# A vision-transformer layer in fp32 on one core: tiles 0 and 1 embedded together, part by part, with new engine orders

## The chip, the core and the metric

One core of a Trainium2 chip runs the whole kernel. The metric is the device time of one execution in microseconds (us), lower is better. A core has five engines that run side by side, each through its own list of instructions: TensorE (PE, with its weight load PEld), VectorE (DVE), ScalarE (ACT), GpSimd (POOL) and SyncE (SP), which here only issues DMA transfers. They wait for one another through semaphores. Matmul results go to PSUM, eight banks of 128 x 512 fp32; everything else that is on the chip lies in SBUF.

## The reference

The input is 32 images of 3 x 96 x 96 pixels. Patches of 16 x 16 give 36 tokens of 768 pixels for each image, 1152 tokens in all. All in fp32:

```python
h = patches @ W.T + b                       # 768 pixels -> 256
# causal self-attention, 16 heads of 16, 36 tokens for each image
n = layernorm(h)
q, k, v = n @ Wq.T + bq, n @ Wk.T + bk, n @ Wv.T + bv
a = softmax(where(causal, q @ k.T / sqrt(16), -inf)) @ v
h = h + a @ Wo.T + bo
# feed-forward with a shift of one token
n = layernorm(h)
n_prev = n shifted by one token within its image, zeros first
xr, xk = mu_r * n + (1 - mu_r) * n_prev, mu_k * n + (1 - mu_k) * n_prev
h = h + sigmoid(xr @ W_r.T) * (square(relu(xk @ W_k.T)) @ W_v.T)
```

## The kernel before

The 1152 tokens form nine tiles of 128 rows. Tiles 0 to 7 hold the first 32 tokens of four images each, tile 8 the last 4 tokens of all 32 images (the "rest"). The groups 0 to 7 of the attention are the tiles 0 to 7; the rest tokens have steps of their own (`rest_score` and so on).

A tile t passes through these pieces. PE: `embed` (six products over 128 pixels each). DVE: `h1` (bank plus `tok_bias`), `stats1`, `moments1`. POOL: `rstd1` (two instructions). DVE: `norm1` into one of two `normed` buffers. PE: `t1` (two transposes, which need the identity matrix in `const`). ACT: `y1` (the copy to SBUF). Then PE makes `v` for each tile, and `q` and `k` for each pair of tiles and each half c of the 256 features; ACT copies them out. `km` (DVE) and `km_last` (ACT) spread the keys by head. For each group g: PE `score`, DVE `scores` (row maximum, difference), ACT `exp`, DVE `sums`, PE `transpose`, ACT `probs`, PE `attend`, DVE `shares`, PE `turn`, ACT `attention`, PE `o`, DVE `o`. v goes through DRAM: SP stores it (`v_out`) and loads it in another layout (`v_in` with four transfers for a group, `rest_v_in` with two for a tile). The second half repeats the normalisation (`t2`, `y2`), mixes with the token before (`scale` on ACT, `sum` on DVE) and has the products `fk`, `r` and `fv` with their pieces on ACT, DVE and POOL.

Which piece comes when on each engine is written out by hand: `PLAN` gives every piece of a kind its place in the engine's list (the piece 0 of the kind first), and `order(engine)` sorts the pieces by place. `PLAN["banks"]` says in which PSUM bank each piece's result lies. `claim` makes PE wait, before it writes a bank, until whatever the bank held before has been read. `score` always uses banks 0 and 1.

SP's list starts with all the loads: for n = 0, 1, 2 the part n of the embedding's weights (256 KB) and the part n of tile 0's pixels (128 KB); then tile 1's pixels in one transfer of 384 KB, the bias (128 KB, the same row for each partition), `const` (184 KB), tile 2's pixels, and so on. PE starts with 17 products of zeros; `embed(0)` then waits for each part by itself. The order of PE in the kernel before is embed 0, 1, 2, t1 0, embed 3, t1 1, t1 2, v 0, 1, 2, t1 3, k and q of the first tiles, v 3, score 0, and so on; the embeddings of tiles 4 to 8 stand between scores and attends, the last at place 48 of 132.

## Time and profile before

| what | before |
|---|---|
| time, median of 3 runs (lowest to highest) | 119.47 us (118.77 to 119.97) |
| the profiled execution's own time | 119.8 us |
| its span, first to last instruction | 118.0 us |
| PE busy | 110.4 us, 94% of the span |
| DVE, ACT, POOL busy | 70.3, 59.0, 34.3 us |
| instructions | 3465 |
| DMA | 12.62 MB |
| granted clock of PE, mean | 1.000 |

The span is what the profile sees; the time of the same execution is 1.8 us longer. Busy times are sums over an engine's instructions; PE's instructions overlap their neighbours a little, so that the start of one to the start of the next says more about its rate than its own duration does.

### The profile page before, as it was taken

Reading aid. Unit: us, or ns where it says so; the run is one execution under the profiler, and the core shown is the slowest. Engines: PE = TensorE matmul, PEld = TensorE weight load, DVE = VectorE, ACT = ScalarE, POOL = GpSimd, SP = SyncE. Lnnn points to the kernel's source line nnn. Section 1 sums busy time; section 2 is a strip of 40 time slices with the busy share of each in tenths; the row PEclk is TensorE's granted clock in tenths of the full one; section 3 lists DMA queues with packets and bytes.
Section 4 is the critical chain, followed back from the end, with each engine's and each line's share of the span. In section 5 each row is a group of like instructions: output and inputs, shape, how many; then the busy total and the mean of one; then the engine's idle time right before and its main releaser. Section 6 shows DMA issues by size and latency. Waiting matters only on the chain.

```text
span 118.0 us, 3465 instructions
## 1 busy us (share of the span) xinstructions
PE 110.4 (94%) x1351; PEld 90.8 (77%) x1351; DVE 70.3 (60%) x162; ACT 59.0 (50%) x151; POOL 34.3 (29%) x61
## 2 busy tenths in 40 slices
PE   6877999999999999999999999869999999999990
PEld 4547888887778888877788888657878888888870
DVE  4703656214988971235795648969596967179052
ACT  4000014594923425590265867918614988996410
POOL 8500445600002344000446174002205641034040
DMA  3899999722556101324420250331000002002113
GB/s 102 251 268 294 409 384 391 276 52 55 144 158 143 45 3 55 90 88 134 115 68 0 69 154 6 44 39 16 9 0 6 0 5 86 0 0 94 47 44 133
DMA packets 13385, 12.62 MB, mean 107 GB/s; under 512 B 5688, under 2 KB 11064, under 8 KB 13368
## 3 DMA queue, kind: packets, MB, share of 16 engines
q1 hardware_dynamic: 13368, 12.39, 34.7%
q8 instruction: 11, 0.18, 0.7%
q14 instruction: 6, 0.05, 0.1%
HBM read 10.02 MB, written 2.36 MB: 105 GB/s over the span
## 4 chain that ended last, share of the span: by engine, by line
PE 88%; DMA 5%; SPq 2%; issue 2%; DVE 1%
PE psum L736 47%; PE psum L748 18%; DMA pix<-patches 5%; PE psum L800 4%; PE psum L754 4%; PE psum L790 4%; PE psum L779 3%; PE psum L810 2%; PE psum L850 2%; PE psum L769 2%; PE psum L827 1%; SPq L337 1%; SPq L335 1%; PE psum L838 1%; PE psum L865 1%
## 5 line engine op out<-in xcount | busy, mean ns | idle before, releaser
L748 PE MATMUL psum<-tok_w,pix 128*128 128x256 f32 x108 | 25.2, 383 | 1.9 <-DMA pix<-patches 1.9
L748 PEld LDWEIGHTS psum<-tok_w,pix 128*128 128x128 f32 x108 | 19.6, 190 | 5.6 <-DMA pix<-patches 1.5
L528 POOL TENSOR_SCALAR var_eps<-moments 128x1 f32<-128x1 f32 x18 | 4.2, 236 | 58.3 <-DVE moments L566 58.3
L736 PE MATMUL psum<-w,y 128*128 128x256 f32 x72 | 17.9, 382 | 0.0
L736 PE MATMUL psum<-y,w 128*128 128x256 f32 (+1 forms) x80 | 17.7, 364 | 0.0
L736 PEld LDWEIGHTS psum<-y,w 128*128 128x128 f32 x80 | 13.7, 190 | 2.4 <-issue 0.4
L736 PEld LDWEIGHTS psum<-w,y 128*128 128x128 f32 x72 | 12.9, 190 | 2.0 <-issue 0.4
L393 ACT ACTIVATE y<-psum 128x256 f32<-128x256 f32 x9 | 3.3, 381 | 19.2 <-PE psum L754 19.1
L531 POOL TENSOR_TENSOR rstd<-var_eps,power 128x1 f32<-128x1 f32 x18 | 10.4, 575 | 1.5
L690 DVE SCALAR_TENSOR_TENSOR mixed<-y,one_less_mu,mixed 128x256 f32<-128x256 f32 (+1 forms) x20 | 9.1, 498 | 2.6 <-ACT mixed L493 2.6
L576 DVE TENSOR_SCALAR normed<-h,moments,rstd 128x256 f32<-128x256 f32 x18 | 7.4, 417 | 4.7 <-POOL rstd L531 2.8
L620 DVE TENSOR_REDUCE row_max<-psum 128x16 f32<-128x512 f32 x8 | 5.4, 676 | 6.9 <-PE psum L779 6.9
L612 DVE TENSOR_TENSOR km<-kT,const 128x1024 f32<-128x1024 f32 x4 | 4.9, 1225 | 7.7 <-ACT kT L412 7.6
L587 DVE TENSOR_TENSOR h<-psum,tok_bias 128x256 f32<-128x256 f32 x9 | 3.7, 417 | 9.1 <-DMA tok_bias<-b_tok 5.3
L736 PE MATMUL psum<-w,mixed 128*128 128x256 f32 x36 | 8.7, 382 | 0.0
L560 POOL TENSOR_TENSOR h<-gate,h 128x256 f32<-128x256 f32 x7 | 5.3, 759 | 11.5 <-DVE gate L697 11.2
L493 ACT ACTIVATE mixed<-y,cols 128x256 f32<-128x256 f32 (+1 forms) x20 | 8.6, 485 | 0.1
L736 PE MATMUL psum<-mixed,w 128*128 128x256 f32 (+1 forms) x40 | 8.6, 362 | 0.0
L736 PE MATMUL psum<-w,keys_sq 128*128 128x256 f32 x36 | 8.4, 379 | 0.0
L445 ACT ACTIVATE pT<-psum 128x512 f32<-128x512 f32 x8 | 4.8, 595 | 6.4 <-PE psum L790 6.3
L545 POOL TENSOR_TENSOR h<-h,o_bias 128x256 f32<-128x256 f32 x9 | 6.5, 730 | 4.9 <-DVE normed L576 4.9
L736 PEld LDWEIGHTS psum<-mixed,w 128*128 128x128 f32 x40 | 6.9, 190 | 1.1 <-ACT pT L445 0.2
(74 smaller groups left out, 176.8 us busy)
## 6 DMA issues: line engine op xcount, KB each, us to landing
pix<-patches SPq DMA_DIRECT2D x8, 384.0 KB, 7.0
v_rest<-v_far SPq DMA_DIRECT2D x18, 128.0 KB
v_far<-v_near SPq DMA_DIRECT2D x9, 128.0 KB, 3.0
out<-h SPq DMA_DIRECT2D x9, 128.0 KB, 1.7
vb<-v_far SPq DMA_DIRECT2D x32, 32.0 KB, 1.8
tok_w<-w_tok SPq DMA_DIRECT2D x3, 256.0 KB, 4.0
pix<-patches SPq DMA_DIRECT2D x3, 128.0 KB, 4.1
w<-w_k SPq DMA_DIRECT2D x1, 256.0 KB, 6.7
```

Of the source, the lines that this page charges most:

```text
L445: nc.scalar.activation(pT[:, g % 2], home("transpose", g).rearrange("p (s n) -> p s n", s=SETS), ACT.Copy).then_inc(pT_ready, 1)
L493: nc.scalar.activation(mixed[:, u % 2, which, c, 0:mix_size(u)].rearrange("p (b q) -> p b q", q=n), y2[:, c, batches, 1 + q.start:1 + q.st ...
L531: nc.gpsimd.tensor_tensor(rstd[:, which, t:t + 1], var_eps[:, which, t:t + 1], power[:], ALU.pow).then_inc(rstd_ready[which], 1)
L545: nc.gpsimd.tensor_tensor(h[:, t], h[:, t], o_bias[:], ALU.add).then_inc(resid_ready, 1)
L560: nc.gpsimd.tensor_tensor(h[:, t], gate[:, t % GATE_RING], h[:, t], ALU.add).then_inc(final_ready, 1)
L576: nc.vector.tensor_scalar(normed[:, which, t % 2], h[:, t], moments[:, which, t, 0:1], rstd[:, which, t:t + 1], ALU.subtract, ALU.mult).th ...
L612: nc.vector.tensor_tensor(km[:, u % KM_RING, 0], kT[:, 0, u * n:(u + 1) * n, 0:HEADQ].unsqueeze(2) .to_broadcast([P, n, QUAD, HEADQ]), qua ...
L620: nc.vector.tensor_reduce(row_max[:, g % 2], main_scores, AX.X, ALU.max).then_inc(max_ready, 1)
L690: last = nc.vector.scalar_tensor_tensor(here, y2[:, c, batches, q], one_less_mu[:, which, c:c + 1], here, ALU.mult, ALU.add)
L736: last = nc.tensor.matmul(result, stationary(f), moving(f), start=f == 0, stop=f == FC - 1)
L748: last = nc.tensor.matmul(b[:, 0:DIM], pix[:, t, c], tok_w[:, c], start=c == 0, stop=c == PC - 1)
L754: last = nc.tensor.transpose(b[:, c * P:(c + 1) * P], normed[:, which, t % 2, c * P:(c + 1) * P], ident)
```

## The change

SP's list: beside the part n of tile 0's pixels, the part n of tile 1's pixels is now a transfer of 128 KB of its own, so that nine transfers (weights, tile 0, tile 1, three times) stand first. The bias follows as the tenth, then tile 2, `const`, tile 3, the weights of k, the columns of biases, tile 4, and so on.

PE's list: a new function `embed_first_two` claims two banks and multiplies, for each part, first tile 0's pixels and then tile 1's, each as its transfer has landed. All nine embeddings now stand in the first 15 places. The first places are embed 0 and 1, embed 2, t1 0, t1 1, embed 3, 4, t1 2, embed 5, t1 3, embed 6, t1 4, embed 7, t1 5, embed 8, t1 6, v 0. From place 41 on: score 3, k 2 (both halves), v 6, 7, 8, k 3, score 4, k 3, transpose 0, k 4, score 5, k 4, attend 0, transpose 1, 2, 3, score 6, turn 0, transpose 4, attend 1, score 7, attend 2, turn 1, attend 3, transpose 5, o 0, turn 2, o 1, turn 3, attend 4, rest_score, attend 5. ACT, DVE, POOL, SP and the banks get new places to match. The same pieces run with the same shapes; only the first loads are cut otherwise.

The diff, without the places of GpSimd and most banks:

```diff
--- before.py
+++ after.py
@@ -67,98 +67,98 @@
 
 PLAN = {
     "scalar": {
-                "y1": [0, 1, 2, 6, 23, 27, 31, 41, 47],
-                "v": [3, 4, 5, 14, 26, 32, 36, 45, 52],
-                "k": [7, 8, 15, 17, 33, 34, 46, 48, 53, 54],
-                "km_last": [9, 18, 35, 49],
-                "q": [10, 11, 12, 13, 29, 30, 43, 44, 50, 51],
-                "exp": [16, 19, 22, 25, 38, 42, 56, 61],
-                "probs": [20, 21, 24, 28, 40, 55, 59, 65],
-                "attention": [37, 39, 57, 58, 73, 74, 76, 77],
-                "y2": [60, 62, 79, 80, 85, 86, 98, 100, 105],
-                "scale": [63, 64, 81, 83, 88, 90, 102, 104, 106, 107],
-                "rest_exp": [66],
-                "fk": [67, 68, 87, 89, 95, 97, 108, 109, 112, 113],
-                "square": [69, 70, 92, 94, 96, 99, 110, 111, 117, 118],
-                "rest_probs": [71, 72],
-                "r": [75, 82, 91, 93, 101, 103, 114, 115, 116],
-                "rest_tokens": [78],
-                "rest_attention": [84],
+                "y1": [0, 1, 2, 3, 4, 5, 6, 8, 12],
+                "v": [7, 9, 10, 15, 16, 17, 37, 38, 39],
+                "k": [11, 13, 20, 21, 34, 35, 40, 41, 51, 57],
+                "km_last": [14, 22, 36, 44],
+                "q": [18, 19, 24, 26, 27, 28, 29, 30, 31, 32],
+                "exp": [23, 25, 33, 42, 45, 48, 53, 58],
+                "probs": [43, 46, 47, 50, 52, 55, 60, 61],
+                "attention": [49, 54, 56, 59, 66, 69, 82, 84],
+                "rest_exp": [62],
+                "y2": [63, 67, 72, 74, 85, 86, 94, 100, 105],
+                "rest_probs": [64, 65],
+                "scale": [68, 70, 80, 83, 87, 92, 101, 103, 107, 114],
+                "rest_tokens": [71],
+                "fk": [73, 76, 88, 93, 96, 102, 106, 108, 113, 115],
+                "square": [75, 78, 90, 95, 97, 104, 109, 111, 116, 117],
+                "rest_attention": [77],
+                "r": [79, 81, 89, 91, 98, 99, 110, 112, 118],
     },
...
     "vector": {
-                "h1": [0, 4, 8, 13, 23, 29, 37, 43, 48],
-                "stats1": [1, 6, 9, 14, 25, 31, 38, 44, 50],
-                "moments1": [2, 7, 10, 15, 27, 33, 39, 46, 52],
-                "constants": [3],
-                "norm1": [5, 11, 12, 16, 30, 36, 40, 49, 56],
-                "km": [17, 19, 41, 62],
-                "scores": [18, 20, 24, 32, 45, 51, 65, 68],
-                "sums": [21, 22, 28, 35, 47, 55, 67, 71],
-                "shares": [26, 34, 42, 53, 66, 69, 80, 81],
-                "o": [54, 57, 70, 72, 89, 90, 95, 97, 110],
-                "stats2": [58, 59, 73, 82, 91, 92, 96, 101, 112],
-                "moments2": [60, 61, 77, 83, 93, 94, 99, 102, 113],
-                "norm2": [63, 64, 79, 88, 98, 100, 104, 106, 114],
-                "sum": [74, 76, 103, 105, 109, 111, 115, 118, 119, 121],
-                "rest_scores": [75],
-                "rest_sums": [78],
-                "rest_mask": [84, 85, 86, 87],
-                "fv": [107, 108, 116, 117, 120, 122, 123, 124, 126],
+                "h1": [0, 2, 8, 12, 16, 20, 24, 29, 33],
+                "stats1": [1, 4, 10, 14, 18, 22, 26, 30, 34],
+                "moments1": [3, 5, 11, 15, 19, 23, 27, 31, 35],
+                "norm1": [6, 7, 13, 17, 21, 25, 28, 32, 36],
+                "constants": [9],
+                "km": [37, 39, 45, 47],
+                "scores": [38, 40, 43, 44, 46, 48, 51, 55],
+                "sums": [41, 42, 50, 53, 58, 65, 91, 94],
+                "shares": [49, 52, 54, 56, 61, 69, 93, 96],
+                "o": [57, 59, 70, 72, 82, 84, 100, 106, 110],
+                "stats2": [60, 62, 73, 74, 86, 87, 102, 107, 112],
+                "moments2": [63, 64, 79, 80, 89, 90, 103, 108, 113],
+                "norm2": [66, 68, 83, 85, 92, 95, 105, 111, 114],
+                "rest_scores": [67],
+                "rest_sums": [71],
+                "rest_mask": [75, 76, 77, 78],
+                "sum": [81, 88, 97, 99, 104, 109, 115, 118, 119, 120],
+                "fv": [98, 101, 116, 117, 121, 122, 123, 124, 126],
                 "late_out": [125, 127],
     },
     "tensor": {
-                "embed": [0, 1, 2, 4, 23, 27, 32, 46, 48],
-                "t1": [3, 5, 6, 10, 30, 34, 39, 53, 59],
-                "v": [7, 8, 9, 17, 33, 40, 43, 57, 64],
-                "k": [11, 12, 19, 20, 41, 42, 58, 60, 65, 67],
-                "q": [13, 14, 15, 16, 37, 38, 55, 56, 62, 63],
-                "score": [18, 21, 24, 28, 47, 49, 66, 73],
-                "transpose": [22, 26, 31, 36, 51, 68, 75, 80],
-                "attend": [25, 29, 35, 44, 61, 74, 79, 83],
-                "turn": [45, 50, 69, 70, 86, 87, 93, 94],
-                "o": [52, 54, 76, 77, 91, 92, 96, 97, 108],
-                "t2": [71, 72, 98, 99, 101, 103, 113, 114, 117],
-                "rest_score": [78],
-                "fk": [81, 82, 106, 107, 111, 112, 121, 122, 123, 124],
-                "rest_transpose": [84, 85],
-                "r": [88, 100, 109, 110, 115, 116, 125, 126, 127],
-                "rest_attend": [89, 90],
-                "rest_select": [95],
-                "fv": [102, 105, 118, 119, 120, 128, 129, 130, 131],
-                "rest_turn": [104],
+                "embed": [0, 1, 2, 5, 6, 8, 10, 12, 14],
+                "t1": [3, 4, 7, 9, 11, 13, 15, 17, 21],
+                "v": [16, 18, 19, 23, 24, 25, 44, 45, 46],
+                "k": [20, 22, 28, 30, 42, 43, 47, 49, 51, 53],
+                "q": [26, 27, 31, 33, 34, 35, 36, 38, 39, 40],
+                "score": [29, 32, 37, 41, 48, 52, 58, 62],
+                "transpose": [50, 55, 56, 57, 60, 66, 74, 75],
+                "attend": [54, 61, 63, 65, 71, 73, 86, 87],
+                "turn": [59, 64, 68, 70, 82, 85, 99, 102],
+                "o": [67, 69, 77, 78, 88, 89, 104, 108, 111],
+                "rest_score": [72],
+                "t2": [76, 81, 91, 93, 98, 103, 110, 115, 117],
+                "rest_transpose": [79, 80],
+                "rest_attend": [83, 84],
+                "rest_select": [90],
+                "fk": [92, 94, 105, 109, 112, 116, 120, 121, 124, 125],
+                "rest_turn": [95],
+                "r": [96, 97, 106, 107, 113, 114, 122, 123, 128],
+                "fv": [100, 101, 118, 119, 126, 127, 129, 130, 131],
     },
     "sync": {
-                "v_out": [0, 1, 2, 6, 12, 14, 17, 21, 24],
-                "v_in": [3, 4, 5, 10, 13, 16, 19, 22],
-                "rest_v_in": [7, 8, 9, 11, 15, 18, 20, 23, 25],
+                "v_out": [0, 1, 2, 5, 6, 7, 18, 19, 20],
+                "v_in": [3, 4, 8, 9, 10, 11, 21, 22],
+                "rest_v_in": [12, 13, 14, 15, 16, 17, 23, 24, 25],
                 "out": [26, 27, 28, 29, 30, 31, 32, 33, 34],
     },
     "banks": {
-                "embed": [2, 3, 2, 4, 3, 3, 2, 6, 5],
-                "t1": [3, 3, 2, 2, 3, 5, 5, 6, 6],
-                "transpose": [4, 5, 5, 4, 4, 2, 3, 7],
-                "attend": [4, 4, 2, 3, 4, 4, 5, 4],
-                "turn": [5, 6, 3, 5, 6, 3, 5, 3],
+                "embed": [2, 3, 2, 5, 4, 3, 4, 3, 4],
+                "t1": [3, 4, 5, 5, 5, 5, 3, 4, 4],
+                "transpose": [3, 5, 6, 7, 5, 5, 5, 4],
+                "attend": [3, 6, 3, 6, 5, 3, 5, 6],
+                "turn": [3, 7, 7, 3, 5, 3, 5, 5],
...
@@ -249,7 +249,7 @@
         bank = [psum[:, n, :] for n in range(8)]
 
         dma_pix = [sem(f"dma_pix{t}") for t in range(TILES)]
-        dma_first = [sem(f"dma_first{n}") for n in range(W_TOK_PARTS)]
+        dma_first = [[sem(f"dma_first{t}_{n}") for n in range(W_TOK_PARTS)] for t in range(2)]
         dma_w = [sem(f"dma_w{n}") for n in range(7)]
         dma_wtok = [sem(f"dma_wtok{n}") for n in range(W_TOK_PARTS)]
         dma_const, dma_bias, dma_o_bias, dma_cols = sem("dma_const"), sem("dma_bias"), sem("dma_o_bias"), sem("dma_cols")
@@ -334,19 +334,20 @@
             for n in range(W_TOK_PARTS):
                 sp.dma_start(tok_w[:, n * part:(n + 1) * part], w_tok[:, n * part:(n + 1) * part]
                              ).then_inc(dma_wtok[n], 16)
-                sp.dma_start(pix[:, 0, n * part:(n + 1) * part], patches[0][:, n * part:(n + 1) * part]
-                             ).then_inc(dma_first[n], 16)
-            for t in range(1, TILES):
+                for t in range(2):
+                    sp.dma_start(pix[:, t, n * part:(n + 1) * part], patches[t][:, n * part:(n + 1) * part]
+                                 ).then_inc(dma_first[t][n], 16)
+            sp.dma_start(tok_bias[:], b_tok.to_broadcast([P, DIM])).then_inc(dma_bias, 16)
+            for t in range(2, TILES):
                 sp.dma_start(pix[:, t], patches[t]).then_inc(dma_pix[t], 16)
-                if t == 1:
-                    sp.dma_start(tok_bias[:], b_tok.to_broadcast([P, DIM])).then_inc(dma_bias, 16)
+                if t == 2:
                     sp.dma_start(const[:], consts).then_inc(dma_const, 16)
-                if t == 2:
+                if t == 3:
+                    load_weight(WK)
                     sp.dma_start(cols[:], columns).then_inc(dma_cols, 16)
-                    load_weight(WK)
-                if t == 3:
+                if t == 4:
                     load_weight(WQ)
-                if t == 4:
+                if t == 5:
                     load_weight(WV)
                 if t == 6:
                     sp.dma_start(o_bias[:], b_o.to_broadcast([P, DIM])).then_inc(dma_o_bias, 16)
@@ -736,15 +737,24 @@
                     last = nc.tensor.matmul(result, stationary(f), moving(f), start=f == 0, stop=f == FC - 1)
                 return last
 
+            def embed_first_two():
+
+                b = [claim("embed", (t,), (h_ready[0], t + 1)) for t in range(2)]
+                part = PC // W_TOK_PARTS
+                for n in range(W_TOK_PARTS):
+                    pe.wait_ge(dma_wtok[n], 16)
+                    for t in range(2):
+                        pe.wait_ge(dma_first[t][n], 16)
+                        for c in range(n * part, (n + 1) * part):
+                            last = nc.tensor.matmul(b[t][:, 0:DIM], pix[:, t, c], tok_w[:, c], start=c == 0,
+                                                    stop=c == PC - 1)
+                        if n == W_TOK_PARTS - 1:
+                            last.then_inc(embedded, 1)
+
             def embed(t):
                 b = claim("embed", (t,), (h_ready[0], t + 1))
-                if t:
-                    pe.wait_ge(dma_pix[t], 16)
-                part = PC // W_TOK_PARTS
+                pe.wait_ge(dma_pix[t], 16)
                 for c in range(PC):
-                    if t == 0 and c % part == 0:
-                        pe.wait_ge(dma_wtok[c // part], 16)
-                        pe.wait_ge(dma_first[c // part], 16)
                     last = nc.tensor.matmul(b[:, 0:DIM], pix[:, t, c], tok_w[:, c], start=c == 0, stop=c == PC - 1)
                 last.then_inc(embedded, 1)
 
@@ -882,7 +892,9 @@
                 nc.tensor.matmul(bank[7][:, 0:DIM], zeros_bf[:, 0:P], zeros_bf[:], start=True, stop=True)
 
             for kind, *a in order("tensor"):
-                if kind == "embed":
+                if kind == "embed" and a == [0]:
+                    embed_first_two()
+                if kind == "embed" and a[0] > 1:
                     embed(*a)
                 if kind == "t1":
                     t, = a
```

## Rows read from the trace of the kernel before

**Rows 1.** The page: busy time of TensorE; the ended-last chain by engine.

```profile
PE 110.4 (94%) x1351; PEld 90.8 (77%) x1351; DVE 70.3 (60%) x162; ACT 59.0 (50%) x151; POOL 34.3 (29%) x61
...
PE 88%; DMA 5%; SPq 2%; issue 2%; DVE 1%
```

**Rows 2.** The ended-last chain in order of time: start us, us, what.

```profile
3.50 5.89 DMA pix<-patches
...
9.44 5.49 PE psum L748 x24
14.93 0.22 PE psum L754 x2
```

**Rows 3.** Timeline of PE, first 15 us: start, us, instruction, idle before.

```profile
6.29 2.07 PE L748 MATMUL psum<-tok_w,pix 128*128 128x256 f32 x8 [0.86 <-DMA pix<-patches]
9.44 5.49 PE L748 MATMUL psum<-tok_w,pix 128*128 128x256 f32 x24 [1.07 <-DMA pix<-patches]
...
14.98 2.75 PE L748 MATMUL psum<-tok_w,pix 128*128 128x256 f32 x12
```

**Rows 4.** Timeline of SP: the issue of tile 2's pixels.

```profile
4.93 0.43 SPq L340 DMA_DIRECT2D pix<-patches  x1
```

**Rows 5.** DMA issues of 4.2 to 5: KB, us from issue to landing.

```profile
pix<-patches SPq DMA_DIRECT2D x1, 384.0 KB, 7.0
```

**Rows 6.** Timeline of DVE and POOL, 10 to 18 us.

```profile
10.51 0.42 DVE L587 TENSOR_TENSOR h<-psum,tok_bias 128x256 f32<-128x256 f32 x1 [5.26 <-DMA tok_bias<-b_tok]
...
11.79 0.22 POOL L528 TENSOR_SCALAR var_eps<-moments 128x1 f32<-128x1 f32 x1 [7.12 <-DVE moments L566]
...
12.09 0.61 POOL L531 TENSOR_TENSOR rstd<-var_eps,power 128x1 f32<-128x1 f32 x1
...
16.53 0.57 POOL L531 TENSOR_TENSOR rstd<-var_eps,power 128x1 f32<-128x1 f32 x1
17.14 0.41 DVE L576 TENSOR_SCALAR normed<-h,moments,rstd 128x256 f32<-128x256 f32 x1 [0.77 <-POOL rstd L531]
```

**Rows 7.** DMA view of 3 to 6, 9 to 12, 12 to 15 us.

```profile
DMA packets 562, 0.76 MB, mean 252 GB/s; under 512 B 63, under 2 KB 326, under 8 KB 562
q1 hardware_dynamic: 562, 0.76, 88.5%
...
DMA packets 582, 0.92 MB, mean 305 GB/s; under 512 B 194, under 2 KB 278, under 8 KB 582
...
DMA packets 539, 1.23 MB, mean 409 GB/s; under 512 B 60, under 2 KB 60, under 8 KB 539
q1 hardware_dynamic: 539, 1.23, 103.5%
```

**Rows 8.** The ended-last chain: one score (two rows), one attend.

```profile
27.32 0.23 PE psum L769 x8
27.55 0.46 PE psum L779 x32
...
34.50 0.58 PE psum L800 x32
```

**Rows 9.** ACT's groups by form: busy us and mean ns, idle before.

```profile
L423 ACT ACTIVATE km<-kT,const 128x256 f32<-128x256 f32 x16 | 6.8, 497 | 0.2
L438 ACT ACTIVATE probs<-diff 128x512 f32<-128x512 f32 x8 | 5.0, 624 | 3.7 <-DVE diff L624 3.7
L445 ACT ACTIVATE pT<-psum 128x512 f32<-128x512 f32 x8 | 4.8, 595 | 6.4 <-PE psum L790 6.3
L451 ACT ACTIVATE y<-psum,cols 128x128 f32<-128x128 f32 x16 | 4.6, 370 | 5.3 <-PE psum L810 5.3
L412 ACT ACTIVATE kT<-psum,cols 128x256 f32<-128x256 f32 x8 | 3.8, 471 | 3.9 <-PE psum L736 3.9
```

**Rows 10.** Windows: stretch, length, busy PE, PEld, DVE, ACT, POOL, clock, DMA.

```profile
50.00:68.00 18.00, 18.00 (x224) 14.59 (x223) 11.51 (x28) 9.78 (x25) 4.80 (x11) 1.00 0.29 80
```

**Rows 11.** Timeline of PE: the last products of rest_score.

```profile
75.08 1.23 PE L827 MATMUL psum<-kT,rest_q 128*32 128x36 f32 x119
77.78 0.28 PE L827 MATMUL psum<-kT,rest_q 128*32 128x36 f32 x9 [1.47 <-issue]
```

**Rows 12.** The page and the DMA view of 75 to 76: instruction queue.

```profile
q8 instruction: 11, 0.18, 0.7%
...
q8 instruction: 1, 0.02, 8.0%
```

More of the change, by code:

```diff
@@ L88 @@
     "gpsimd": {
-                "rstd1": [0, 1, 2, 3, 8, 10, 12, 14, 17],
-                "residual": [4, 5, 6, 7, 9, 11, 13, 16, 18],
+                "rstd1": [0, 1, 2, 3, 6, 9, 12, 14, 17],
+                "residual": [4, 5, 7, 8, 10, 11, 13, 16, 18],
                 "zero_mix": [15],
-                "rstd2": [19, 20, 22, 23, 24, 25, 26, 27, 30],
-                "rest_q": [21],
-                "early_out": [28, 29, 31, 32, 33, 34, 35],
+                "rest_q": [19],
+                "rstd2": [20, 21, 22, 23, 24, 25, 28, 29, 30],
@@ L95 @@
+                "early_out": [26, 27, 31, 32, 33, 34, 35],
     },
     "vector": {
[3 rows of a table removed]
[L100 to L105 removed]
[4 rows of a table removed]
[L110 to L111 removed]
@@ L144 @@
     "banks": {
[L145 removed]
[4 rows of a table removed]
[L150 to L152 removed]
+                "embed": [2, 3, 2, 5, 4, 3, 4, 3, 4],
[4 rows of a table added]
+                "transpose": [3, 5, 6, 7, 5, 5, 5, 4],
+                "attend": [3, 6, 3, 6, 5, 3, 5, 6],
+                "turn": [3, 7, 7, 3, 5, 3, 5, 5],
                 "rest_transpose": [7, 2],
[L154 removed]
+                "rest_attend": [(7, 6), (4, 2)],
                 "rest_select": [4],
[L156 removed]
[5 rows of a table removed]
+                "rest_turn": [4],
[5 rows of a table added]
     },
```

2 lines of the change are left out of this document (removed), and 16 rows, old and new, of the table PLAN.

## The prediction

> **What bounds the kernel now.** I read the page's busy times and the shares of the chain that ended last first, then that chain in order of time, then the timelines of the stages that the change touches. PE is busy for 94% of the span and carries 88% of the chain [rows 1]. The chain has one DMA piece, the landing of tile 1's pixels: issued at 3.50, 5.89 us long, and from 9.44 on PE works almost without a gap [rows 2]. So a change can win in two places only: in what PE gets done before about 15 us, where it still waits for data, and in the few waits behind. Otherwise the amount of PE work, which the change leaves alone, sets the end. Before 9.44 PE has embedded tile 0 and waited 0.86 and 1.07 us for pixels; from 9.44 it does tiles 1 and 2, 24 products in one row, then the two transposes of tile 0, and tile 3 begins at 14.98 [rows 3]. That is (14.98 - 9.44 - 0.22) / 24 = 0.222 us for a product in the record, 2.66 us for an embedding, 0.89 us for any of the four-product pieces (k, q, v, o, fk, r, fv). The 0.22 is the pair of transposes [rows 2].
>
> **Step 1: the first two tiles.** The bytes ahead of the last part are the same as those ahead of tile 1's pixels before: 768 KB of weights and 768 KB of pixels. If only bytes counted, the last part would land at 9.40 again, and all that PE would have left is its four products on tile 1, 4 x 0.222 = 0.89 us, in place of twelve. PE would be ready for tile 2 at 10.3 where it was at 9.44 + 2.66 = 12.1: 1.8 us earlier. That gain is not kept, by steps 2 and 3. SP issues two more transfers ahead of the bias; an issue takes 0.43 us and one starts each 0.47, beside DMA engines that are behind anyway, so this is hidden.
>
> The cut of tile 1's pixels into 1 KB packets costs something. From 3 to 6 us 562 packets with a mean of 1.35 KB took 88.5% of 16 engines, 3 x 16 x 0.885 / 562 = 76 ns each; from 12 to 15 us 539 packets with a mean of 2.28 KB took 3 x 16 x 1.035 / 539 = 92 ns [rows 7]. A straight line through the two gives 69 ns at 1 KB and 105 ns at 3 KB. 384 packets of 1 KB in place of 128 of 3 KB are then 128 x (207 - 105) ns / 16 = 0.8 us later. The other bound is 0, bytes alone; below nothing is excluded, since the bytes ahead are no fewer. The early window differs from the late one by more than packet size (it falls together with the two long memsets of the V buffer), so the line overstates the slope. I take 0.15 us, near the lower end.
>
> The Trainium skill, DMA: Bandwidth & Descriptors, section Rules for kernel authors, speaks against the cut: coalesce many small transfers into one; its section on the anatomy of one DMA counts about 2.0 us fixed for each on GpSimd's path. Paid one behind the other, two more would bring the time to about 4 us above the sum. Here the transfers overlap: one issue follows another each 0.47 us while each takes several us to land, so I leave it at a small chance.
>
> **Step 2: tile 2's pixels.** Before, they were issued at 4.93 [rows 4] and landed 7.0 us later, at 11.93 [rows 5], just ahead of PE at 12.1. `const` (184 KB) no longer lies in front of them; at the 305 GB/s of 9 to 12 us [rows 7] that is 0.188 / 0.305 = 0.6 us. They land at 11.3. PE, ready at 10.3, waits 1.0 us; tile 2 is embedded from 11.3 to 14.0. Of 1.8 us 0.8 are left. `const` itself then lands at about 11.9, ahead of its first reader.
>
> **Step 3: the first transposes.** The bias stands behind the same bytes, so `h1` 0 begins at 10.51 again, and it was the landing of the bias that ended DVE's wait [rows 6]. From its start to the end of `rstd1` 0 the trace has 12.70 - 10.51 = 2.19 us. In the new order `h1` 1 (0.42) is put in between, while `constants` leaves it: `rstd1` 0 ends at 13.1, `norm1` 0 at 13.55, in time for t1 0 at 14.0. `rstd1` 1 follows on POOL after another (12.09 - 11.79) + 0.61 = 0.91 us, at 14.05; `norm1` starts 0.04 after it, as the row at 17.14 does after 16.53 + 0.57, and takes 0.41: 14.5. PE has done t1 0 at 14.2 and now stands at t1 1, which before had all of embed 3 ahead of it, until 14.55. Queued behind it are embed 3 and everything else on PE. Embed 3 starts at 14.55 + 0.22 = 14.77. Before it started at 14.98 with one tile's transposes done, now with two: the gain is 14.98 + 0.22 - 14.77 = **0.4 us**. Less step 1's 0.15 it is 0.25.
>
> **Step 4: the embeddings taken out of the attention.** From 14.8 PE has 15.6 us of embeddings, fed by DMA at some 400 GB/s [rows 7]: 384 KB of pixels and 256 KB of a weight need 1.6 us, one embedding takes 2.66. No wait there. DVE needs for a tile some 1.6 us of those 2.66. Nothing lost until `v` 0.
>
> The price comes later. The embeddings were work that PE could do while the softmax steps ran. Now, between the end of score 3 and `rest_score`, PE has 9 whole products (8.0 us), two half ones (0.9), 4 scores of 0.23 + 0.46 (2.8) and 5 attends of 0.58 (2.9) [rows 8], 6 transposes of four (2.6) and 4 turns (0.9): 18.1 us. ACT has in its list for the same stretch 4 `k` (1.9) and two half ones (0.7), 8 `km_last` instructions of 0.497 (4.0), 3 `v` (at most 0.471 each, 1.4), 5 `exp` of 0.624 (3.1), 6 `probs` of 0.595 (3.6) and 8 halves of `attention` of 0.370 (3.0) [rows 9]: 17.7 us. That is 98% of PE's time, where before from 50 to 68 us ACT was busy for 9.78 of 18.0 us [rows 10]. Followed piece by piece, the order still fits: at turn 1, attend 2, transpose 5 and attend 3 PE arrives within 0.3 us of ACT's release of the bank or of pT. Nine pieces of ACT stand in such a place. Lower bound: nothing lost, or 0.1 gained where transposes now stand together. Upper bound: 0.2 us at each of nine, 1.8. I take 0.2, as the durations leave no stall of size. The queue of SP is moved too (v_out 3 to 5 behind v_in 1, twelve rest_v_in in one row ahead of v_out 6), with nobody waiting: v 6 comes out of PE only later.
>
> **Step 5: the rest and the end.** `rest_score` keeps its 130 products, within which PE stood still for 1.47 us with nothing named as its releaser [rows 11]; one instruction packet moves in that same second, of 11 in all [rows 12]. I take the idle as a refill of PE's instructions that comes too late for 1.2 us of very short ones. They are as short and as many in the new order, with attend 4 ahead and attend 5 behind: it stays. The end of the list has the same `fv`, `late_out` and store of tile 8; the feed-forward's handoffs leave 0.1 us or more at each. Zero.
>
> The Trainium skill, Runtime: NRT & Kernel Launch, section Instruction fetch mechanics, has PE's instructions refilled in 16 KiB blocks of 256 and calls the cost of crossing a block mostly hidden. The packets agree in size (0.18 MB / 11 is 16 KB); the idle of 1.47 us in the same place speaks against "hidden". By the rule the idle would have another cause and need not come again.
>
> **The sum.** The profiled execution had 119.8 us, 1.8 of it outside its span, and lies 0.33 above the median of the runs shown, 119.47. -0.4 (steps 1 to 3) + 0.15 (packets) + 0.2 (step 4) = -0.05. In the frame of the median: **119.4 us**, no change that can be told; for this kernel about 1%, 1.2 us, can be told from none.
>
> **The rivals.**
> - *ACT paces the attention stretch* (slower). Place: score 3 to `rest_score`. For it: 17.7 us of ACT in 18.1 of PE with order fixed on both. Against: ACT's queued instructions overlap, so its real pace is shorter than the sum. It decides once the handoffs lose over 0.1 us each; at 0.2 for nine the time is 119.4 + 1.6 = 121.0. Chance 0.20.
> - *A second refill stall* (slower). Two `rest_attend` (128 products), one turn, attend 6 and 7 (64) now stand in a row of 3.4 us. At 1.5 us: 120.9. Chance 0.07.
> - *The refill stall is gone* (faster), by another alignment of blocks and stretch, or as the skill's rule has it: 119.4 - 1.5 = 117.9. Chance 0.13.
> - *The cut does not do what it says*: the parts land 0.8 us late, and with them bias and tile 2. 119.4 + 0.65 = 120.05. Chance 0.10, within 1%.
> - My forecast: 0.50, with a range of its own of 118.3 to 120.6, by the bounds of steps 3 and 4.
>
> **The numbers.** Faster by over 1% (below 118.3) is the third rival and 0.05 of the forecast's edge, 0.18; slower (above 120.7) the first two, 0.27; the rest 0.55. The range goes from the case without the stall, 117.8, to just beyond the slower ones, 121.2.
>
> **What will show it.** Right: embed 2 starts near 11.3 behind a wait for pixels, embed 3 near 14.8 behind a wait of some 0.3 us for `normed`; PE idle once within `rest_score`; no PE wait over 0.3 us elsewhere. Wrong: embed 3 later than 15.2 (packets), several PE waits on ACT between 50 and 70 us (first rival), or an "issue" gap that is missing or comes twice. If the clock granted to PE fell below 1.00 anywhere, every step would be off.

## The result, and the profile after

The changed kernel takes 122.88 us in the median of four runs (121.95, 122.17, 123.58, 123.58); beside them the kernel before took 119.72 us in four. The ratio is 1.026, with an interval of 1.0145 to 1.0381: slower by 3.2 us where 119.4 was forecast, and outside the range, which ended at 121.2. The profiled execution is one of 123.58 us, with a span of 121.8 us and a mean granted clock of 0.986. The two runs at 0.998, 121.95 and 122.17, are 2.3 us above the kernel before: that much is lost without any fall of the clock.

The page answers [rows 1] so: TensorE (PE) is busy for 2.6 us more with the same 1351 products, and carries 82% of the chain. The row of the granted clock, in 40 slices of 3.05 us, dips in two of them.

```profile
PE 113.0 (93%) x1351; PEld 93.9 (77%) x1351; DVE 73.6 (60%) x162; ACT 58.8 (48%) x151; POOL 34.8 (29%) x61
PEclk9999999999999999999999999998599999999999
PE 82%; DMA 5%; SPq 3%; issue 3%; DVE 3%
```

The start answers [rows 2] and [rows 3]. From PE's timeline (start, length, instruction, count, idle before it and what ended that), from SP's, and from the ended-last chain:

```profile
4.64 6.00 PE L749 MATMUL psum<-tok_w,pix 128*128 128x256 f32 x24
12.06 2.83 PE L758 MATMUL psum<-tok_w,pix 128*128 128x256 f32 x12 [1.43 <-DMA pix<-patches]
14.73 0.60 PE L764 MATMUL psum<-const,normed 128*128 128x128 f32 x4
...
5.40 0.43 SPq L342 DMA_DIRECT2D pix<-patches  x1
...
5.40 6.53 DMA pix<-patches
11.93 0.14 issue
12.06 2.83 PE psum L758 x12
14.89 0.44 PE psum L764 x4
15.33 5.18 PE psum L758 x24
```

The joint embedding is done at 10.64, so step 1 holds but for 0.34 us. Then PE waits for tile 2's pixels until 11.93, the same moment at which tile 2's pixels landed before [rows 4, 5]. Embed 3 starts at 15.17 in the timeline against 14.98 before. It now has two tiles' transposes ahead of it instead of one (0.22), so the net gain at the start is 0.03 us. VectorE (DVE) and GpSimd (POOL) answer [rows 6]: `h` 0 begins 0.44 us later than before, since the bias, issued 0.47 us later, lands later, and the second `normed` is ready at 14.61, ahead of PE.

```profile
10.95 0.42 DVE L588 TENSOR_TENSOR h<-psum,tok_bias 128x256 f32<-128x256 f32 x1 [5.69 <-DMA tok_bias<-b_tok]
14.20 0.41 DVE L577 TENSOR_SCALAR normed<-h,moments,rstd 128x256 f32<-128x256 f32 x1 [0.47 <-POOL rstd L532]
13.57 0.59 POOL L532 TENSOR_TENSOR rstd<-var_eps,power 128x1 f32<-128x1 f32 x1
```

Behind the start, PE's timeline has four idles over 0.2 us. Before, the same list had one, the 1.47 us of [rows 11].

```profile
66.23 0.30 PE L779 MATMUL psum<-causal_bf,ident_bf 64*32 64x256 bf16 x8 [0.36 <-DVE diff L625]
68.31 0.65 PE L810 MATMUL psum<-vb,pT 128*32 128x64 f32 x31 [0.21 <-issue]
76.40 0.33 PE L764 MATMUL psum<-const,normed 128*128 128x128 f32 x1 [0.87 <-issue]
83.28 0.65 PE L860 MATMUL psum<-v_rest,rest_pT 36*32 36x128 f32 x26 [1.66 <-issue]
```

Three have no releaser, "issue": 0.21 + 0.87 + 1.66 = 2.74 us, 1.27 more than before. The other one, at 66.23, stands ahead of the first products of score 7. These write banks 0 and 1, which DVE must have read for group 6 (`diff`). The chain shows what that place costs: score 6's products take 0.73 us where the same 32 took 0.46 [rows 8], then PE waits for `diff`, and the next eight take 0.30 instead of 0.23: 0.27 + 0.36 + 0.07 = 0.7 us. The 0.27 need not be DVE's: orders_only and after_shift240 (below) have 0.55 for the same products.

```profile
63.80 0.73 PE psum L789 x32
...
65.98 0.25 issue
66.23 0.30 PE psum L779 x8
66.53 0.45 PE psum L789 x32
```

The dip of the clock follows the 1.66 us idle. In windows (stretch, length, busy PE, PEld, DVE, ACT, POOL, granted clock, DMA share, GB/s), with two rows of the chain in that stretch:

```profile
83.30:84.20 0.90, 0.90 (x28) 0.56 (x28) 0.20 (x1) 0.00 (x0) 0.00 (x0) 1.00 0.00 0
84.20:87.60 3.40, 3.40 (x69) 2.93 (x69) 2.01 (x6) 1.43 (x4) 1.85 (x4) 0.54 0.02 7
...
84.30 1.70 PE psum L810 x64
86.00 2.87 PE psum L737 x8
```

From 83.30 to 84.20 PE's clock is still at its upper level, 2.4 GHz. Over the next 3.40 us the granted clock is 0.54: all but the first moments are at the lower level, 1.2 GHz. The two rows cost 1.03 and 1.92 us in a kernel with the same order there and a full clock (after_shift240 below): 1.6 us lost.

**The account** of the profiled execution. PE's last product ends at 118.76, before at 114.95: +3.8. Of that -0.03 is the start, +1.27 the refills, +1.6 the clock and +0.7 scores 6 and 7. A wait of 0.14 us ahead of the feed-forward's tail and small ones make up the rest.

ScalarE (ACT) is not the pace. In the window of [rows 10] it works more than before, 12.70 us instead of 9.78, but of 17.64 us of PE; two of its long groups stand idle for PE (columns as in [rows 9]), and PE has no wait over 0.2 us that ends with ACT:

```profile
50.00:68.00 18.00, 17.64 (x368) 14.12 (x366) 13.49 (x20) 12.70 (x30) 3.73 (x1) 1.00 0.60 162
...
L452 ACT ACTIVATE y<-psum,cols 128x128 f32<-128x128 f32 x16 | 5.0, 363 | 3.5 <-PE psum L820 3.5
L446 ACT ACTIVATE pT<-psum 128x512 f32<-128x512 f32 x8 | 4.5, 591 | 3.6 <-PE psum L800 2.3 <-PE psum L810 1.3
```

### The profile page after: what moved, and what is told of

Same layout as the page of the kernel before. It is cut to its first block, busy times and chain, and to the rows that moved or that the text cites. A ratio compares the mean times of both kernels' runs of the same rounds, so it can differ in the third digit from the quotient of the medians.

```text
span 121.8 us, 3466 instructions
## 1 busy us (share of the span) xinstructions
PE 113.0 (93%) x1351; PEld 93.9 (77%) x1351; DVE 73.6 (60%) x162; ACT 58.8 (48%) x151; POOL 34.8 (29%) x61
## 4 chain that ended last, share of the span: by engine, by line
PE 82%; DMA 5%; SPq 3%; issue 3%; DVE 3%
PE psum L737 45%; PE psum L758 15%; DMA pix<-patches 5%; PE psum L810 4%; PE psum L764 4%; PE psum L789 3%; PE psum L800 3%; SPq L338 2%; PE psum L860 2%; PE psum L779 2%; PE psum L820 2%; DVE mixed L691 1%; PE psum L837 1%; SPq L335 1%; PE psum L875 1%
## 5 line engine op out<-in xcount | busy, mean ns | idle before, releaser
L758 PE MATMUL psum<-tok_w,pix 128*128 128x256 f32 x84 | 19.2, 380 | 1.4 <-DMA pix<-patches 1.4
L737 PE MATMUL psum<-w,y 128*128 128x256 f32 x72 | 18.4, 397 | 0.0
L758 PEld LDWEIGHTS psum<-tok_w,pix 128*128 128x128 f32 x84 | 15.5, 190 | 3.7 <-DVE h L588 1.8
L737 PEld LDWEIGHTS psum<-w,y 128*128 128x128 f32 x72 | 13.6, 200 | 2.0 <-issue 0.2
L737 PE MATMUL psum<-mixed,w 128*128 128x256 f32 (+1 forms) x40 | 9.1, 358 | 0.0
L550 POOL TENSOR_TENSOR rest_q<-rest_qT,const 128x2048 f32<-128x2048 f32 x1 | 3.7, 3726 | 16.9 <-ACT rest_qT L403 16.9
L613 DVE TENSOR_TENSOR km<-kT,const 128x1024 f32<-128x1024 f32 x4 | 6.7, 1663 | 2.1 <-ACT kT L413 2.0
L764 PE MATMUL psum<-const,normed 128*128 128x128 f32 x36 | 7.0, 276 | 0.9 <-issue 0.9
L737 PEld LDWEIGHTS psum<-w,mixed 128*128 128x128 f32 x36 | 6.7, 190 | 1.3 <-ACT relu L504 0.5
```

Of the source, the lines that this page charges most:

```text
L613: nc.vector.tensor_tensor(km[:, u % KM_RING, 0], kT[:, 0, u * n:(u + 1) * n, 0:HEADQ].unsqueeze(2) .to_broadcast([P, n, QUAD, HEADQ]), qua ...
L737: last = nc.tensor.matmul(result, stationary(f), moving(f), start=f == 0, stop=f == FC - 1)
L758: last = nc.tensor.matmul(b[:, 0:DIM], pix[:, t, c], tok_w[:, c], start=c == 0, stop=c == PC - 1)
L764: last = nc.tensor.transpose(b[:, c * P:(c + 1) * P], normed[:, which, t % 2, c * P:(c + 1) * P], ident)
```

## The experiments

Fifteen kernels were run, each against the kernel before on the same chip. "Issue" means an idle of PE without a releaser; a run's clock is the mean over its span, so that 0.986 stands for some 3 us at the lower level (121.8 x 0.014 x 2 = 3.4) and 0.972 for some 7. The mean does not say where they lie.

### Which half of the change is slow

**loads_only**: the new loads and the joint embedding, in the old orders and banks.

Against the kernel before:

```diff
+                for t in range(2):
+                    sp.dma_start(pix[:, t, n * part:(n + 1) * part], patches[t][:, n * part:(n + 1) * part]
+                                 ).then_inc(dma_first[t][n], 16)
...
+                if kind == "embed" and a == [0]:
+                    embed_first_two()
```

> The new loads and the joint embedding of tiles 0 and 1, with every order and bank of the kernel before. If the loads are without effect on the end (tile 2's pixels landed at 11.93 us in both traces), tile 3's embedding starts within 0.2 us of 14.98 and the time is that of the kernel before, 119.7, give or take 0.5. If the cut into small packets costs, up to 120.5. My prediction's steps 1 to 3 say 0.25 us faster. If the loads are what made the change slow, 122 or more.

Measured: 121.08 us, ratio 1.012 (1.0077 to 1.0164), between the cases named. The loads lose time in the old orders, in the first 16 us:

```profile
12.26 2.83 PE L758 MATMUL psum<-tok_w,pix 128*128 128x256 f32 x12 [1.46 <-DMA pix<-patches]
16.04 0.41 PE L764 MATMUL psum<-const,normed 128*128 128x128 f32 x2 [0.96 <-DVE normed L577]
79.34 0.28 PE L837 MATMUL psum<-kT,rest_q 128*32 128x36 f32 x9 [1.74 <-issue]
...
14.52 0.23 DVE L599 CAST ident_bf<-const 128x128 bf16<-128x128 f32 x1 [2.30 <-DMA cols<-columns]
```

DVE's old order has `constants` ahead of `norm1` 0, and `columns` was moved behind tile 3's pixels and a weight; DVE waits 2.30 us for it, and PE 0.96 us for DVE. The change avoids this by putting `constants` later. The one refill idle is in `rest_score`, as before.

**orders_only**: the new orders and banks, with the old loads and embedding.

Two of the changed lists, against the kernel before:

```diff
-                "constants": [3],
+                "constants": [9],
...
-                "scores": [18, 20, 24, 32, 45, 51, 65, 68],
+                "scores": [38, 40, 43, 44, 46, 48, 51, 55],
```

> The new orders and banks with the loads of the kernel before. Theory: the orders carry the loss, by refills of PE's instructions that come too late (2.7 us of idle in the changed kernel against 1.5 before), a wait of score 7 for DVE, and in some runs a halved clock: 122 to 123, with idle of PE within attend 3, the first transposes of t2 and the second rest_attend, as in the changed kernel. Rival (the loads carry it): 119.7.

Measured: 123.55 us, ratio 1.030 (1.0225 to 1.0367), a little above the forecast: all of the loss. It has the DVE wait (0.40) and idles of 1.42 and 1.66 us with no releaser. Three of its four runs have a clock of 0.986 or less.

**loads_cols_early**: loads_only with `columns` ahead of tile 3's pixels. Against loads_only:

```diff
                 if t == 2:
                     sp.dma_start(const[:], consts).then_inc(dma_const, 16)
+                    sp.dma_start(cols[:], columns).then_inc(dma_cols, 16)
                 if t == 3:
                     load_weight(WK)
-                    sp.dma_start(cols[:], columns).then_inc(dma_cols, 16)
```

> The new loads with the orders of before, but the columns of biases again ahead of tile 3's pixels. The new loads alone cost 1.2%: DVE's constants waited for the columns until 14.52 us and held back norm1 0, for which PE stood 0.96 us. Theory: with the columns early tile 3's embedding starts at 15.0 to 15.3 in place of 16.29 and the time is 119.6 to 120. Rival (the cut into small packets costs by itself): it stays at 120.8 or more.

Measured: 119.25 us in ten runs, ratio 0.997 (0.9949 to 0.999). Embed 3 begins at 14.72; both are a little earlier than forecast. So the new loads by themselves are worth at most some 0.3 us, and the cut of tile 1's pixels into three shows no price against that. One of the ten runs had a clock of 0.986 and 121.93 us. The loss belongs to the orders.

### What the "issue" idles are

I counted instructions in the compiled list of PE (64 bytes each, two for each product: load and multiply). Every idle of this kind over 0.2 us ends at instruction number 200 or 201 after a multiple of 256: before at 1992, after at 1481, 1993 and 2249. 256 of 64 bytes are 16 KB, the size of one packet of the instruction queue [rows 12]. Each idle ends 2.2 to 2.8 us after such a packet. The packet that belongs to the longest one, in the DMA view of 80 to 81 us (40 slices, its place at 80.6):

```profile
DMA  0000000000000000000000000900000000000000
q8 instruction: 1, 0.02, 6.7%
```

83.28 - 80.6 = 2.7 us. If that is the mechanism, adding instructions at the start must move the idles, and nothing else. In the following kernels 5 of the 17 warm-up products are replaced by very small ones, which take about the same time.

**before_shift112**: 112 more instructions than before.

```diff
-WARM_UP = 17
+WARM_UP = 12
...
+            for n in range(61):
+                at = n % GB * HEADQ
+                nc.tensor.matmul(bank[7][at:at + HEADQ, 0:SEQ], zeros_bf[:, 0:HEADQ], zeros_bf[:, 0:SEQ], start=True,
+                                 stop=True, tile_position=(0, at), skip_group_check=True)
```

> The kernel before, with 5 of the 17 warm-up products replaced by 61 tiny ones on the same zeros: 112 more PE instructions ahead of the first embedding, nothing else. In the compiled programs all four idle gaps that end a few us after an instruction packet stand at PE instruction 199 plus a multiple of 256. Theory (a refill for each block of 256 instructions, 3.9 us or more from one to the next needed): the boundaries move 112 instructions ahead, no block is then shorter than 4.0 us by the trace of before, and the idle of 1.47 us within rest_score goes: 118.4, with no idle over 0.4 us after 15 us. Rival (the idle belongs to the place or the data): it stays within rest_score, 119.7.

Measured: 118.45 us, ratio 0.989 (0.9842 to 0.9936). The idle in `rest_score` is gone, and one of 0.62 us stands in `rest_attend`, at number 2504. That one I had not expected at this size.

**before_shift208**: the same with 109 small products, which put number 2249 into attend 6.

> The kernel before with 5 of its 17 warm-up products replaced by 109 tiny ones: 208 more PE instructions ahead of the embeddings. The refill theory, other side: a boundary now falls 48 instructions into rest_score and the next 256 behind it, so that this block lasts 1.5 us by the trace of before, where the kernel before has 2.9. The idle ought to grow from 1.5 to 2.5 us or more and to end at an instruction whose number is 200 modulo 256, in attend 6 or just behind: 120.6 to 121.2. Rival (the extra warm-up itself is what made the kernel with 112 more instructions fast): 118.5, as that one.

Measured: 120.14 us in ten runs, ratio 1.003 (0.9998 to 1.006). The idle is where it was expected, but smaller, and the time is below the forecast. The profiled execution was the fastest of the ten, 118.95 us, so that the others' idle may be longer:

```profile
77.18 0.47 PE L800 MATMUL psum<-vb,pT 128*32 128x64 f32 x17 [0.88 <-issue]
```

**after_shift240**: the changed kernel with 125 small products (240 instructions more).

> The changed kernel, with 5 of its 17 warm-up products replaced by 125 tiny ones: 240 more PE instructions ahead of the first embedding. By the refill theory the shortest block then has 3.8 us, where it had 2.3: the gaps of 0.2, 0.9 and 1.7 us go or shrink to under 0.3 in all, and with them the halved clock, if that came from the long idle: 119.7 to 120.5. Rival (DVE and ACT handoffs are the loss): 122 to 123 as it was.

Measured: 121.31 us, ratio 1.015 (1.0078 to 1.0213). Of three idles one is left, at number 2505. It was expected to go, and the time is above the forecast for it. Half of the 3.2 us has come back, 1.6 in the medians:

```profile
82.71 0.62 PE L860 MATMUL psum<-v_rest,rest_pT 36*32 36x128 f32 x18 [1.61 <-issue]
```

**after_shift80**: the changed kernel with 45 small products.

> The changed kernel with 80 more PE instructions ahead. A boundary then lies at the start of rest_score and the next behind attend 5, 1.2 us apart by the trace of the changed kernel, the shortest of all positions. Refill theory: a gap of 1.5 to 2.5 us at an instruction of number 201 modulo 256 in or behind attend 5, one more in the rest_attend: 122.5 to 124, not faster than the changed kernel. Rival (any extra warm-up makes the kernel faster): 121.3, as with 240.

Measured: 121.32 us, ratio 1.013 (1.009 to 1.0174), where I had expected no less than 122.5. The idles moved out of `rest_attend` into attends:

```profile
75.14 0.65 PE L810 MATMUL psum<-vb,pT 128*32 128x64 f32 x30 [1.83 <-issue]
84.83 0.31 PE L810 MATMUL psum<-vb,pT 128*32 128x64 f32 x6 [1.28 <-issue]
```

Their sum, 3.11 us, is larger than the changed kernel's 2.74, and yet the median is 1.6 us lower. Part of that is the clock, which is 0.996 or more in all four runs; against the changed kernel's two runs at 0.998 the gain is only 0.7. So this run shows that the idles move with the numbers, and does not show what they cost. Position predicts the place of an idle in all these kernels; its size I could predict only roughly.

### The wait for DVE at score 7

**after_score7_later**: score 7 and attend 2 change places.

```diff
-                "score": [29, 32, 37, 41, 48, 52, 58, 62],
+                "score": [29, 32, 37, 41, 48, 52, 58, 63],
...
-                "attend": [54, 61, 63, 65, 71, 73, 86, 87],
+                "attend": [54, 61, 62, 65, 71, 73, 86, 87],
```

> The changed kernel with score 7 and attend 2 swapped on PE. In the changed kernel PE waits 0.4 us for DVE's difference of group 6 at score 7. Theory: that wait goes, attend 2 fills it, and the time falls by 0.3 to 0.5 us from 122.9, unless the refill gaps behind grow by as much (the refills set the pace there): then 122.9 again, with the idle moved into the gap at instruction 1480 or 1992.

Measured: 123.17 us, ratio 1.031 (1.0248 to 1.0365). The wait for DVE is gone, and nothing is won. The idles of the three refills are 0.48, 1.14 and 1.66 us, 0.54 more than without the exchange, at the same instruction numbers. The profiled execution, 124.18 us, also lost time at its start to the clock (see below).

**after_shift240_score7**: the same exchange in after_shift240.

> The changed kernel with 240 more PE instructions ahead and score 7 behind attend 2. The swap gained nothing where refill gaps of 0.5 and 1.1 us followed it; here the only gap is 13 us later. If the gaps had swallowed the gain, it shows here: 120.8 to 121.0 against 121.3. If the wait for DVE was only moved to the next bank, 121.3.

Measured: 121.83 us, ratio 1.018 (1.0107 to 1.0242). Its idle in `rest_attend` is 1.89 us instead of 1.61. Its two runs at full clock had 120.88 and 121.07, at the expected time; the two others 122.58 and 122.99, at 0.986 and 0.984. Time won ahead of a late refill was partly taken back by the refill in both.

### The clock

Over the kernels with the changed orders, 10 of 20 runs of those that have the idle of 1.6 us or more in `rest_attend` show a clock of 0.986 or less, and none of four where it lies elsewhere (after_shift80). That is a correlation, and a weak one, since the mean does not say where the clock fell. Two of these ten executions have a trace. In the changed kernel's the dip lies behind the `rest_attend` idle. In after_score7_later's it lies at the start, behind PE's wait for tile 2's pixels, and the idle of 1.66 us in `rest_attend` is followed by full clock. So it is in a kernel with the old orders, combined_pixels_first (below), at 0.986:

```profile
12.79 4.51 PE L758 MATMUL psum<-tok_w,pix 128*128 128x256 f32 x12 [1.94 <-DMA pix<-patches]
...
12.76 4.32 PE L759 MATMUL psum<-tok_w,pix 128*128 128x256 f32 x12 [2.59 <-DVE h L589]
```

The twelve products take 2.83 us at full clock; in both traces the granted clock is 0.50 from 14 to 16 us. These are the two longest waits at this place in all traces, the others having 1.50 us or less. How many of the other dips of the new loads lie there is open, and orders_only, with the old loads, has three of its own.

Three kernels put an idle in by hand, into the fastest one of the next section, which has the old loads and no refill idle.

**pause_long**: POOL fills a small tile six times between the rest's first and second attend, and PE waits for it.

```diff
+                    if a == [3]:
+                        for m in range(6):
+                            pool.wait_ge(rest_attended if not m else paused, max(m, 1))
+                            nc.gpsimd.memset(pause[:], 0.0).then_inc(paused, 1)
...
+                if n == 0:
+                    pe.wait_ge(paused, 6)
```

> The best kernel so far (instructions shifted by 112, query-key product o 4 between the rest's first and second attend; 118.0 us, granted clock 1.00) with an idle of TensorE put in by hand: six small fills of GpSimd, each waiting for the one before, start when the rest's first attend is done, and o 4 waits for the last; an idle of some 1.7 us where the changed kernel has its 1.66 us. Theory, the clock falls behind an idle of that length: in about half of the runs the granted clock is 0.986 or less and the time 118.0 + 1.7 + 1.5 = 121.2 us, in the others 119.7. Rival, something else of the new orders makes it fall: the clock is 0.998 or more in all five runs, 119.7 us.

Measured: 5 of 12 runs at a clock of 0.986 or less (121.48 to 121.77 us, one at 0.972 with 123.70), the others 119.46 to 120.59; of 29 runs of the kernel before on that chip none. Adding the idle is enough. The trace is of the run at 0.972: the clock is at the lower level from the end of the idle on for some 7 us, and a row of four products takes 2.08 us:

```profile
85.47 2.08 PE L742 MATMUL psum<-w,y 128*128 128x256 f32 x4 [1.65 <-POOL pause L545]
```

**pause_short**: four fills instead of six.

> The same with four fills, an idle of some 1.1 us. Theory, length decides: no run at 0.986, 119.1 us in all. Rival, any idle at this place is enough: as many slow-clocked runs as with the long idle, and 120.6 us in those.

The same row at full clock, in a trace of this kernel at 0.998:

```profile
84.60 1.13 PE L742 MATMUL psum<-w,y 128*128 128x256 f32 x4 [1.14 <-POOL pause L545]
```

Measured: 119.84 us; 2 of 12 runs at 0.972 (122.71 and 123.35). Neither theory had that. With so few runs the two counts, 5 and 2 of 12, can't be told apart; the shorter idle is not free of the effect.

**pause_late**: six fills behind query-key product r 3, where PE does whole products before and after.

> Six fills again, but behind query-key product r 3 of the tail, ahead of the next step of the sum's order. Theory, length decides wherever it lies: about half of the runs at 0.986 or less and 121.2 us. Rival, the place decides (what TensorE does ahead of and behind the idle): full clock in all five, 119.7 us.

```profile
99.17 1.99 PE L743 MATMUL psum<-mixed,w 128*128 128x256 f32 x8 [1.63 <-POOL pause L546]
```

Measured: 120.15 us, 0 of 12 below 0.996. The same idle costs only itself there. 0 of 12 against 5 of 12 speaks for the place counting as well as the length. Whether what lies ahead of it or behind it decides, these runs don't tell.

### The faster versions

**before_spread_shift112**: before_shift112, with `o` 4 between the two `rest_attend`, so that PE uses its instructions up less fast there.

```diff
-                "o": [52, 54, 76, 77, 91, 92, 96, 97, 108],
+                "o": [52, 54, 76, 77, 90, 92, 96, 97, 108],
...
-                "rest_attend": [89, 90],
+                "rest_attend": [89, 91],
```

> The kernel before with 112 more PE instructions ahead and o 4 moved in between the two rest_attend. The run without the move still had an idle of 0.6 us in the second rest_attend. If the density of short instructions is what outruns the refill, 0.9 us of a long product inside the block takes this idle away: 117.9, no idle over 0.2 us after 15 us. If only the position counts, 118.45 with 0.6 us idle.

Measured: 118.01 us, ratio 0.986 (0.9824 to 0.9905). No refill idle is left; from 15 to 113 us PE is busy for 97.94 of 98.00:

```profile
15.00:113.00 98.00, 97.94 (x1295) 81.22 (x1294) 62.13 (x146) 57.62 (x150) 28.52 (x50) 1.00 0.27 81
```

**combined**: this with the loads of loads_cols_early.

```diff
+                for t in range(2):
+                    sp.dma_start(pix[:, t, n * part:(n + 1) * part], patches[t][:, n * part:(n + 1) * part]
+                                 ).then_inc(dma_first[t][n], 16)
...
+                if kind == "embed" and a == [0]:
+                    embed_first_two()
```

> The orders of before with o 4 between the two rest_attend, 112 more PE instructions ahead, and the new loads with the columns early. The run without the new loads had 118.0, the new loads with early columns gained 0.3% on the kernel before. If the two add up: 117.7, no refill gap over 0.2 us. If the loads' gain was in the spread of the landings: 118.0.

Measured: 118.62 us, ratio 0.991 (0.9875 to 0.9941), above both cases named. No gain from the loads here: `v` 0 now waits 0.37 us for its weight.

**combined_pixels_first**: combined, with tile 2's pixels ahead of the bias.

```diff
-            sp.dma_start(tok_bias[:], b_tok.to_broadcast([P, DIM])).then_inc(dma_bias, 16)
+                if t == 2:
+                    sp.dma_start(tok_bias[:], b_tok.to_broadcast([P, DIM])).then_inc(dma_bias, 16)
```

> As the one before, with tile 2's pixels also ahead of the bias. PE waits 1.1 to 1.5 us for these pixels in all kernels with the new loads; 128 KB less in front of them is 0.4 us at 305 GB/s. If that wait ends last: 117.3 to 117.4, and tile 2's embedding starts 0.3 to 0.4 us sooner. If the norm of tile 0 takes its place (the bias is 1 us later), PE stands before t1 0 and nothing or less is gained: 117.7 to 118.3.

Measured: 118.39 us, ratio 0.986 (0.9823 to 0.9903). It can't be told from before_spread_shift112, and the 117.3 to 117.4 hoped for did not come. In its trace the pixels did not end the wait: embed 2 writes the bank of tile 0, and DVE's `h` 0, which reads that bank, had to wait for the later bias until 12.28 (the wait of 2.59 us above). Both beat the kernel before by 1.4% and the changed one by 4%.

## Why the prediction was wrong

**The failed step is 5**, "it stays ... Zero". I had read the idle of 1.47 us as a late refill, which the shifts confirm, and then tied it to `rest_score`, because of its short products. It is tied to an instruction's number. The new orders move other work to number 1993 (a transpose) and put 1481 and 2249 into short products too: three idles, 2.74 us, +1.27 instead of 0. orders_only shows that the loss lies in the orders, and the shifts that the idles go with the numbers. The rival "a second refill stall in the two `rest_attend`" named the place and the size (1.5; measured 1.66) and had a chance of 0.07. It should have had far more. The trace of before showed one idle in one such row, and the change makes a second such row; to count which instructions fall where takes only the two orders.

The Trainium skill, Runtime: NRT & Kernel Launch, section Instruction fetch mechanics, gives 16 KiB blocks of 256 instructions for the refill; the numbers 200 or 201 after a multiple of 256 agree. Its "mostly hidden" does not agree with idles of up to 1.89 us.

**What no step had** is the clock: 1.6 us in the profiled run. The prediction named a granted clock below 1.00 as what would upset every step, without a price or a chance. pause_long shows that an idle of 1.65 us in `rest_attend` brings it in 5 of 12 runs. Where the clock falls, stall and clock together make this rival's price 3.3 us, not 1.5.

**Step 4** was forecast at 0.2 with 1.8 as the bound. What came was 0.7, the wait in it from DVE, not ACT: between scores 6 and 7 PE has one turn, one transpose and one attend, 1.3 us from 64.53 on, as cover for `row_max` and `diff` of 0.70 us each. The rival in which ACT paces the stretch did not come true: no PE wait over 0.2 us there has ACT as its releaser. That ACT had 17.7 us of work for PE's 18.1 said nothing of the handoffs.

**Step 2** failed: the landing at 11.3 was 11.93. Taking 184 KB out of the way gained nothing. Two things differ, and no run separates them: the pixels were issued 0.47 us later, at 5.40 instead of 4.93 [rows 4], and bytes ahead of them went in smaller packets. One pair of traces can't size the packets' price (step 1, taken 0.15) either. The landing also differs between executions with the same loads: 11.93 before and 12.24 in orders_only, 11.93 after and 11.71 in loads_cols_early. So that term stays open. **Step 3**'s wait for the second `normed` was absent since embed 2 was late: its 0.4 us became 0.03, the gain at the start as a whole. Step 1's own term, PE ready at 10.3, was 10.64.

The range failed because its upper end came from one slower case at a time. Refills (1.3), clock (1.6 in about half of the runs), DVE (0.7) and no gain at the start (0.25) came together.

## What to carry to other kernels

The idles of PE that had no releaser and ended at the same instruction number modulo 256 were refills, and a change of the order rearranges them. Count the number for each row of short products, then shift the list (by 80 to 240 cheap instructions here) or put a piece of long products between, before judging an order by its time. Compare both orders at their best shift: here the changed ones still had a ratio of 1.013 where the old ones had 0.989. Where an idle of over a microsecond is in doubt, give the clock behind it a price and a chance of its own.

## What the runs showed of the hardware

- A packet of 16 KB refills 256 of PE's instructions; an idle over 0.2 us ended 2.2 to 2.8 us after one, at the instruction 200 or 201 behind a multiple of 256. Two packets of one kernel came no closer than 3.4 us in any trace. That alone does not explain the longest idle: its packet, at 80.6, came 6.7 us after the one before. Counted along the timeline, PE passed number 2048 at about 79.9 (an estimate), 0.7 us ahead of that packet, and had used up the next 200 instructions at 81.62. What sets a packet's moment stays open: in after_shift240 two came about 1.5 us behind a multiple of 256.
- With an idle of 1.65 us put between short products the mean clock was 0.986 or less in 5 of 12 runs, with 1.14 us in 2 of 12, and with 1.63 us between whole products in none of 12. In the traces PE's clock halved for some 3 us behind 1.66, 1.94 and 2.59 us of idle, and for some 7 us behind 1.65; other idles of 1.66 us were followed by full clock.
- A DVE product of two SBUF operands took 3.00 us instead of 1.22 while POOL's `rest_q` ran:

```profile
51.98 3.73 POOL L550 TENSOR_TENSOR rest_q<-rest_qT,const 128x2048 f32<-128x2048 f32 x1 [16.88 <-ACT rest_qT L403]
53.79 3.00 DVE L613 TENSOR_TENSOR km<-kT,const 128x1024 f32<-128x1024 f32 x1
59.70 1.22 DVE L613 TENSOR_TENSOR km<-kT,const 128x1024 f32<-128x1024 f32 x1
```

`rest_q` ends at 55.71 and `km` 1.08 us later, about its usual length: it seems to have begun only then. Two DVE instructions with an operand in PSUM ran in that time at their usual 0.69 us. The Trainium skill, SBUF — State Buffer, section SBUF: two separate sides, describes such an exclusive lock of a port pair that DVE and GpSimd share; the trace agrees. It cost PE nothing here, as score 4 comes later.
